# A fused feed-forward, recurrent-cell and feed-forward kernel: ScalarE's small instructions after the second half's tanh, and one copy for four transposed states

### What does this kernel compute?

```python
def step(S, inp):                      # for each batch and each of 8 heads
    k, v, q, beta = inp
    kn = k / (jnp.linalg.norm(k, axis=-1, keepdims=True) + 1e-06)
    retrieved = jnp.einsum('bhij,bhj->bhi', S, kn)
    delta = v - retrieved
    S = jnp.tanh(beta[..., None] * S + delta[..., None] * kn[..., None, :])
    Sq = jnp.einsum('bhij,bhj->bhi', S, q)
    out = Sq * jax.nn.silu(Sq)
    return (S, out)

x = x + 0.5 * ffn(layernorm(x))        # 64 experts, top 8 by affinity
x = x + attn(layernorm(x))             # xp = silu(x W_in), projections, the scan above, W_out
x = x + 0.5 * ffn(layernorm(x))
```

### What was edited?

The ScalarE background of slot 2t + 1 and the expert sums now stand behind the second half's tanh, ahead of the two `decayed` instructions. The two copies of a batch of four transposed states, in two steps, become one of 512 columns in the step of the earlier one, an even slot, still ahead of the second tanh; the semaphore counts follow. The takes go to odd slots of four neighbouring steps, one in each. The four query placements go from the end of pass k to odd slots of steps 1, 3, 5 and 7 of pass k + 1. Some slots of the router and of the cell's inputs move to odd ones as well.

```diff
--- before.py
+++ after.py
@@ -92,11 +92,11 @@
 XN, BIASED, MAX, REPLACE, CHOSEN, PICKED = (39, 40), 47, (51, 52), (55, 56), 59, 60
 TOTAL, SCALED, INVERSE, WEIGHTS = 63, 64, 67, (68, 71)
 ROUTE_DVE = (STATS, AGGR, EPS, XN, BIASED, MAX, REPLACE, CHOSEN, PICKED, TOTAL, SCALED, INVERSE, WEIGHTS)
-ROUTE_PE, ROUTE_ACT = (41, 44, 72), (42, 45, 73)
+ROUTE_PE, ROUTE_ACT = (41, 44, 72), (43, 45, 73)
 FIRST_ROUTE_DVE = ((112, 0), (113, 0), 114, (116, 0), 117, (118, 0), (119, 0), 120, 121, 122, 123, 124, (125, 0))
 FIRST_ROUTE_PE, FIRST_ROUTE_ACT = (115, 117, 125), (116, 118, 126)
 LAST_ROUTE_DVE = ((0, 31), (0, 32), 34, (0, 37), 43, (0, 44), (0, 45), 46, 47, 48, 49, 50, (0, 51))
-LAST_ROUTE_PE, LAST_ROUTE_ACT = (38, 40, 52), (40, 42, 53)
+LAST_ROUTE_PE, LAST_ROUTE_ACT = (38, 40, 52), (39, 41, 53)
 
 
 def route_slots(k):
@@ -118,9 +118,9 @@
     return 2 * (BATCH * b + BATCH + 1)
 
 
-def copies_at(b):
-
-    return 2 * (BATCH * b + BATCH + 3), 2 * (BATCH * b + BATCH + 5)
+def copy_at(b):
+
+    return 2 * (BATCH * b + BATCH + 3)
 
 
 def ask_at(b):
@@ -128,13 +128,13 @@
     return 2 * (BATCH * b + BATCH + 7)
 
 
-TAKES = ((82, 84, 85, 86), (18, 20, 21, 22))
-CELL_SILU, CELL_PRODUCT, CELL_MATMUL, CELL_SUM = (88, 24), (95, 27), 28, 29
+TAKES = ((81, 83, 85, 87), (17, 19, 21, 23))
+CELL_SILU, CELL_PRODUCT, CELL_MATMUL, CELL_SUM = (91, 25), (95, 27), 28, 29
 SUMS_AFTER = 39
 INPUTS_DVE = (83, 84, 87, 91, 103, 107, 108, 111)
 INPUTS_PE = (92, 94, 98, 102)
-INPUTS_ACT = (93, 97, 101, 105, 109, 113, 117)
-QUERIES_PE, QUERIES_ACT = 112, (118, 121, 122, 125)
+INPUTS_ACT = (93, 97, 101, 107, 111, 115, 119)
+QUERIES_PE, QUERIES_ACT = 112, (3, 7, 11, 15)
 PLACE_V = {2: ((1, 0), (1, 1))} | {STARTS[r] - 6 + 2 * b: ((r, b),) for r in range(2, NGRP) for b in range(B)}
 
 GD, GT, GA = 11, 3, 3
@@ -462,7 +462,7 @@
             def turn(j, b):
 
                 if j + b > 0:
-                    pe.wait_ge(turned_copied, 2 * (j * NBATCH + b))
+                    pe.wait_ge(turned_copied, j * NBATCH + b)
                 pe.wait_ge(s_done, j * 2 * STEPS + 2 * BATCH * (b + 1) + 2)
                 for i in range(BATCH):
                     ins = pe.transpose(turned_ps[:, P * i:P * i + P], SR[:, (b * BATCH + i) % RING, 2:130], IDENT[:])
@@ -474,7 +474,7 @@
                     pe.wait_ge(queries_placed, G * (j + 1))
                 if b % PER_HALF == 0 and j + b > 0:
                     pe.wait_ge(sq_taken, 4 * (2 * j + b // PER_HALF))
-                pe.wait_ge(turned_copied, 2 * (j * NBATCH + b + 1))
+                pe.wait_ge(turned_copied, j * NBATCH + b + 1)
                 for i in range(BATCH):
                     t = b * BATCH + i
                     ins = pe.matmul(asked_ps[:, 16 * (t % HALF):16 * (t % HALF) + 16], ST[:, b % 2, i, :],
@@ -581,12 +581,11 @@
                 act.activation(SQS[:, HALF * half:HALF * half + HALF, :], SQ[:, HALF * half:HALF * half + HALF, :],
                                ACT.Silu).then_inc(osilu_done, 1)
 
-            def turned_copy(j, b, half):
+            def turned_copy(j, b):
                 act.wait_ge(turned, j * NBATCH + b + 1)
-                if half == 0 and j * NBATCH + b >= 2:
+                if j * NBATCH + b >= 2:
                     act.wait_ge(asked, j * NBATCH + b - 1)
-                act.copy(ST[:, b % 2, 2 * half:2 * half + 2, :].rearrange("p i m -> p (i m)"),
-                         turned_ps[:, 256 * half:256 * half + 256]).then_inc(turned_copied, 1)
+                act.copy(ST[:, b % 2, :, :].rearrange("p i m -> p (i m)"), turned_ps[:]).then_inc(turned_copied, 1)
 
             def place_queries(j, g):
 
@@ -653,9 +652,8 @@
             def background(k, slot):
                 for j in (k - 1, k - 2):
                     for b in range(NBATCH):
-                        for half in range(2):
-                            if there(j) and 2 * STEPS * k + slot == absolute(j, copies_at(b)[half]):
-                                turned_copy(j, b, half)
+                        if there(j) and 2 * STEPS * k + slot == absolute(j, copy_at(b)):
+                            turned_copy(j, b)
                 for s in range(4):
                     if there(k - 1) and slot == TAKES[0][s]:
                         take(k - 1, 0, s)
@@ -681,8 +679,8 @@
                     if there(k) and slot == INPUTS_ACT[n]:
                         cell_inputs(k, n + 1)
                 for g in range(G):
-                    if there(k) and slot == QUERIES_ACT[g]:
-                        place_queries(k, g)
+                    if there(k - 1) and slot == QUERIES_ACT[g]:
+                        place_queries(k - 1, g)
 
             def iteration(k):
                 if k == 1:
@@ -694,16 +692,16 @@
                     if there(k - 1):
                         new_state(k - 1, t, 0)
                     background(k, 2 * t)
-                    background(k, 2 * t + 1)
                     j, after = (k - 1, t + 1) if t + 1 < STEPS else (k, 0)
                     if there(k - 1):
                         new_state(k - 1, t, 1)
+                    background(k, 2 * t + 1)
+                    for p in (k, k + 1):
+                        if ffns(p) and sums_after(p) == (k, t):
+                            sums(p)
                     if there(k - 1) and there(j):
                         for hh in range(2):
                             decayed(j, after, hh)
-                    for p in (k, k + 1):
-                        if ffns(p) and sums_after(p) == (k, t):
-                            sums(p)
                     if there(k - 1) and t in PLACE_V:
                         for r, b in PLACE_V[t]:
                             place_v(k - 1, r, b)
```

### What did one profiled run look like?

The page is one execution under the profiler, slowest core; times in us unless marked ns, Lnnn a source line. Parts: engine busy times, 40 slices in busy tenths (PEclk is TensorE's granted clock), DMA queues, the critical chain, the costliest instruction groups (busy, mean ns, idle before and its releaser), DMA issues.

```text
span 1654.7 us, 40618 instructions
## 1 busy us (share of the span) xinstructions
PE 1337.8 (81%) x8252; PEld 1153.9 (70%) x8252; DVE 1492.4 (90%) x14446; ACT 1437.8 (87%) x5827; POOL 50.4 (3%) x60
## 2 busy tenths in 40 slices
PE   6778888888888888788878888888888888878777
PEld 6677776676667667667766766676677667667666
DVE  4799999999999998999999999999999999998883
ACT  3698898999989998898999989899998999988882
POOL 0000000000000000000000000000000000000000
PEclk9787699999999999999999999999999999998797
DMA  5404022040401304040040404004050310404000
GB/s 130 110 3 110 1 57 56 5 110 5 109 2 40 74 5 110 5 99 12 19 95 5 110 4 94 18 14 100 5 109 1 81 34 7 106 4 109 3 4 2
DMA packets 43500, 81.28 MB, mean 49 GB/s; under 512 B 23856, under 2 KB 32880, under 8 KB 37104
## 3 DMA queue, kind: packets, MB, share of 16 engines
q1 hardware_dynamic: 43248, 78.67, 21.4%
HBM read 75.43 MB, written 3.21 MB: 48 GB/s over the span
## 4 chain that ended last, share of the span: by engine, by line
DVE 58%; ACT 17%; PE 13%; issue 11%; POOL 0%; ACTq 0%; DVEq 0%; POOLq 0%
DVE PR L894 20%; DVE UU L913 12%; DVE WT L907 8%; DVE HG L852 7%; DVE QS L902 5%; ACT SR L651 4%; ACT QS L644 4%; PE up L408 3%; DVE DEL L894 2%; PE acc_ps L429 2%; ACT ST L588 2%; PE up L409 2%; ACT HS L552 2%; ACT SQ L576 2%; ACT QBLK L600 1%
## 5 line engine op out<-in xcount | busy, mean ns | idle before, releaser
L894 DVE CUSTOM_DVE_ANT_0 PR<-SR,KB 128x33 f32<-128x33 f32 x4096 | 618.9, 188 | 83.8 <-ACT SR L651 77.6
L651 ACT ACTIVATE SR<-UU 128x64 f32<-128x64 f32 x2048 | 525.3, 257 | 73.3 <-DVE UU L913 34.0
L644 ACT ACTIVATE QS<-SR,BN 128x32 f32<-128x32 f32 x2048 | 553.4, 318 | 34.0
L408 PE MATMUL up<-XT,WU 128*128 128x256 f32 (+1 forms) x1152 | 371.4, 406 | 206.2 <-DVE HG L852 202.4
L913 DVE TENSOR_TENSOR UU<-QS,WT 128x64 f32<-128x64 f32 x2048 | 447.6, 219 | 9.2 <-DVE WT L907 0.4
L907 DVE TENSOR_TENSOR WT<-KB,DEL 128x64 f32<-128x64 f32 x2048 | 444.9, 217 | 1.0
L408 PEld LDWEIGHTS up<-XT,WU 128*128 128x128 f32 x1152 | 185.1, 202 | 284.6 <-DVE HG L852 278.5
L429 PE MATMUL acc_ps<-WD,HG 128*128 128x128 f32 x2048 | 342.8, 284 | 9.8 <-DVE HG L852 8.4
L429 PEld LDWEIGHTS acc_ps<-WD,HG 128*128 128x128 f32 x2048 | 320.2, 199 | 38.5 <-DVE HG L852 16.7
L894 DVE DVE_READ_ACCUMULATOR2_ANT DEL<- 128x1 f32 x4096 | 333.7, 81 | 0.5 <-issue 0.5
L409 PE MATMUL up<-CT,SEL 128*128 128x256 f32 (+1 forms) x1152 | 324.3, 365 | 0.0
(11 more groups left out here) (100 smaller groups left out, 642.7 us busy)
## 6 DMA issues: line engine op xcount, KB each, us to landing
KB<-key_rows SPq DMA_DIRECT2D x192, 264.0 KB, 9.7
KB<-key_rows SPq DMA_DIRECT2D x64, 198.0 KB, 3.7
KB<-key_rows SPq DMA_DIRECT2D x64, 66.0 KB, 2.0
key_rows<-KT SPq DMA_DIRECT2D x32, 66.0 KB, 2.2
WU<-in_w_up SPq DMA_DIRECT2D x4, 512.0 KB, 6.6
WD<-in_w_down SPq DMA_DIRECT2D x4, 512.0 KB, 7.1
XX<-in_x SPq DMA_DIRECT2D x32, 32.0 KB, 2.1
out_y<-X1OUT SPq DMA_DIRECT2D x32, 32.0 KB, 1.9
```

What stands on the lines that cost most here:

```text
L408: pe.matmul(to[:, cols], WU[:, e, :, :], XT[p % 2][:, both, :], start=True, stop=True)
L644: ins = act.activation(QS[:, 1, :, hh], half_of(SR, (t - 1) % RING, 1).rearrange("p (j g) -> p g j", g=2)[:, hh, :], ACT.Identity, scale=B ...
L651: act.activation(half_of(SR, t % RING, h), UU[:, h, :, :].rearrange("p j g -> p (j g)"), ACT.Tanh).then_inc(s_done, 1)
L894: ins = dve.tensor_tensor_reduce(PR[:, g, :], rows_of(SR, (t - 1) % RING, h)[:, hh, :], rows_of(KB, t, h)[:, hh, :], 1.0, 0.0, ALU.mult, A ...
```

### How fast was the old version?

| What | Before |
|---|---|
| time, median of 3 runs | 1654.99 us (1654.23 to 1656.16) |
| the profiled execution: its time, its span | 1656.54 us, 1654.7 us |
| VectorE (DVE) busy | 1492.4 us, 90% of the span |
| ScalarE (ACT) busy | 1437.8 us, 87% |
| TensorE (PE) busy | 1337.8 us, 81% |
| `turned_copy` (ST, line 588) | 512 instructions of 256 columns, 355 ns each, 181.6 us busy |
| `take` (SQ, line 576) | 128 instructions, 255 ns each |
| `place_queries` (QBLK, line 600) | 64 instructions, 465 ns each |
| chain that ended last | DVE 58%, ACT 17%, PE 13%, issue 11% |

### Faster or slower?

Change in run time: -1.6%.

The changed kernel takes 1629.11 us (median of 4 runs, 1627.93 to 1629.96) beside 1655.58 us for the kernel before: a ratio of 0.9841, with a 95% interval of 0.9824 to 0.9858, so 26.5 us faster. The span of its profiled execution is 1628.1 us.

What follows compares the result with a forecast made beforehand. The prediction took the scan to bound the kernel, with VectorE almost without a gap except in waits for the second half's tanh. A 24 us gain less 10 us for the joined copy gave 14 us faster, 1641 us, range 1618 to 1664.

Steps and rivals of the forecast that it cites:

- the place where VectorE stops: VectorE stops mostly where the second half's tanh comes late: 77.6 us in all, 4.9 us in each of 16 tiles.
- The first term: Second tanh passing ScalarE's small instructions gains 2.9 us a tile: takes 1.4, queries 0.8, router, inputs and neighbouring steps about 0.7.
- The gain of the order: Over 16 tiles: 2.9 us a tile gained at the second tanh, less 1.4 for late decay, leaves 1.5, 24 us.
- the 1.4 us of the forecast: Where a take, query placement or input meets the long copy, second-half decay ends too late for the subtraction: 1.4 us a tile.
- The cost of the joined copy: Copy ahead of the tanh about 0.16 us longer; 0.05 us stalls VectorE in 13 quiet copies a tile, 10 us over 16 tiles.
- The strongest way to the other side: Every long copy delays VectorE by its full 0.16 us, 33 us in all: 9 us loss, 1664 us; chance of slower 0.23.
- the freed steps: Steps losing the second copy gain almost nothing: the tanh starts when its input has just come and the copy is nearly over.

### Why the time came inside the range, with the gain and the copy's cost both too small

The forecast was 1641 us, 14 us faster, from three terms: 2.9 us a tile gained by letting the second tanh pass ScalarE's small instructions, 1.4 us a tile lost again because ScalarE's decay comes late where such an instruction meets the long copy (24 us gained over 16 tiles from these two), and 10 us lost where the joined copy delays the tanh in the other, quiet steps. The kernel took 1629.11 us, 26.5 us faster. The direction was right, and so was the place where VectorE stops. The first term was far too small, the second had the right size from the wrong place, and the third left out what the joined copy does to the tanh in the crowded steps. The errors cancelled in good part; that the time came inside the range is partly luck.

**The main cause.** VectorE and ScalarE hand the two halves of the state to each other, and in the traces each runs its instructions in the order in which they stand. With the small ones of ScalarE (takes, query placements, router and input work) behind the second tanh and the copies left as they were, the kernel fell from 1656.27 to 1595.92 us (60.4 us). The joined copy then takes back 33.2 us: with two copies instead of one, all else as changed, the kernel took 1595.92 instead of 1629.11 us. What was measured is the difference of these two, to 0.7 us. Order and slots need each other: the new order with the old slots gained 20.6 us, and the new slots with the old order, beside the joined copy, 7.0 us.

**Where VectorE stops: right.** The forecast put the loss in the waits for the second tanh, 77.6 us. In the changed kernel they are 14.3 us, and 76.3 us when only the order is undone.

**The gain of the order, 24 us forecast: too small.** By the lengths of the steps (from one first-half tanh to the next, medians over 13 tiles, tiles 2 to 14), before against the new order and slots with two copies, a tile gains 1.30 us at the takes (steps 9 to 12 and 40 to 44), 1.69 us in the steps which lost the query placements (58 to 63) and 1.17 us at the router, the inputs and elsewhere (0.48 + 0.59 + 0.10). It gives back 0.54 us where the placements now stand (steps 1 to 8). The net is 3.62 us, where 1.5 was forecast.

VectorE runs the same instructions in the same order in all these kernels, so the time from one start to the next tells which of them comes earlier or later. By means over these tiles, with step 14 left out, the product that waits for the second tanh comes 4.82 us a tile earlier with the new order and slots and two copies. The forecast had 2.9 us for this, and this is the term that failed most: it was counted from VectorE's idle time in two stretches of 5 us, 0.7 us each time at the takes and 0.8 us at the placements, with 0.7 us for the rest, while the waits of 77.6 us that it set out from are 4.9 us a tile.

The subtraction that waits for the decay comes 1.24 us a tile later with two copies and 1.33 us later in the changed kernel. So the 1.4 us of the forecast, given without a row, had about the right size, but the wrong place: it was to come where a small instruction meets the long copy, and nearly all of it is there with the short copies. The small instructions ahead of the decay are enough for it. (The list of VectorE's waits shows less, 11.3 and 14.2 us over the whole span, as it leaves out the shortest ones.)

The two profiled executions are 59.7 us apart. In sum tiles 2 to 14 became 53.9 us shorter: 44.4 us in the steps without 14, and 9.5 us in step 14, where drops of TensorE's clock that the kernel before has (last section) do not occur with two copies. Another 5.8 us lie outside these tiles.

**The cost of the joined copy, 10 us forecast: too small.** The forecast took 0.16 us more for 256 more columns, from a tanh of 128 and a copy of 256 columns; the trace has 0.215 us (570 against 355 ns). The Trainium skill, "ScalarE: Activation LUTs", section "What ACT_TABLE_LOAD costs", states one element per lane and cycle at 1.2 GHz for an ACTIVATE, 0.833 ns a column, from which I estimate 213 ns for 256 columns. The trace of these copies agrees.

The forecast let only 0.05 us of it reach VectorE in each of 13 quiet steps, since it took most of the 0.12 us from the end of the tanh to the next product for the handover. In step 35 of tile 3 of the changed kernel the product starts 0.03 us after the end of the tanh (392.54 + 0.26 to 392.83), so the handover needs no more; but the tanh there comes 0.20 us later than with two copies, and about 0.10 us reach VectorE. In two quiet steps that carry the copy, 31 and 35, the step grew by 0.10 us each (2.96 against 2.75 us for the two), in 19, 27 and 51 by nothing, in 23, 47 and 63 by 0.08 to 0.15 us. The nine quiet steps come to 0.60 us a tile, near the 0.65 of the forecast.

What it did not count are the crowded steps: 3 and 7 with a placement, 11 and 43 with a take, 55 and 59 with an input grew by 0.97 us a tile together (0.22 us each at a take), and 39, with the expert sums, by 0.20 us. It is the tanh that costs there too and not the decay: over a tile the joined copy brings the product that waits for the tanh 1.22 us later, and the subtraction that waits for the decay 0.09 us. All steps but 14 come to 1.66 us a tile by medians. The profiled executions with one copy and with two are 33.1 us apart. In sum tiles 2 to 14 became 27.9 us longer: 19.2 us in the steps without 14, and 8.7 us in step 14 by the drops of the clock, which no term of the forecast had; another 5.2 us lie outside these tiles.

The strongest way to the other side was put at 33 us of cost from every long copy in full. The copy cost 33.2 us in the changed kernel, but by these other parts, so that the figure agrees is chance. The forecast of a loss did not follow, because the gain was 60 and not 24 us. In the old order the joined copy cost 20.1 us.

**Why the freed steps gave nothing back: right.** With the second copy gone, steps such as 13, 17 and 33 changed by under 0.01 us. In step 35 of tile 3 of the kernel with two copies the short copy lies in the time in which ScalarE waits for the subtraction of the second half: 0.35 us long, it holds ScalarE for only 0.27 us (387.13 to 387.40), while the input of the tanh came at 387.37 (its subtraction started at 387.15 and took 0.22 us). The long one holds it for 0.46 us and is 0.2 us too long for that gap. So the copies fell from 181.6 to 145.8 us busy, and the kernel became slower by them. The Trainium skill, "Perfetto Trace Analysis", section "Optimizing Scalar/DVE Operations", says that breaking up instructions may let work be completed sooner if ScalarE is not saturated but makes other engines wait. This case's runs agree: with ScalarE 86% busy, two copies instead of one took 33.2 us off.

**Moving the joined copy behind the tanh does not hide it.** That version took 1648.02 us, 18.9 us more. The tanh then ran early (VectorE's wait for it 8.2 us), but the decay and the next step's first tanh came late (wait for the decay 46.5 us). In step 35 of tile 3 the lengths were 1.29 us with the short copy, 1.41 us with the long one ahead of the tanh and 1.50 us with it behind.

### What carries over to other kernels?

Where two engines hand a short chain back and forth in order, first place the side work so that the instruction that the other engine waits for never stands behind it, and do that for all of it: moved in part only, it gave a third of the gain. Price an instruction in such a ring by the gap it fits in and not by its busy time: a copy of 0.35 us that fitted the gap could be taken out of its step without making the step shorter, and the one of 0.57 us that did not fit made the kernel 33 us slower, though it saved 36 us of the engine's work. When a change has two parts with opposite signs, measure each alone, since a forecast of their difference can look right with both sizes wrong.

### What did the runs show of TensorE's clock?

In some tiles step 14 takes 2.6 to 2.9 us, where in the others it takes 1.5 to 1.6 us before and 1.46 us in the changed kernel. Stretches of 2 us in tile 7 of the changed kernel (busy us and instructions of PE, PEld, DVE, ACT and POOL, then the granted clock and the DMA):

```profile
736.00:738.00 2.00, 1.25 (x8) 0.98 (x6) 1.55 (x15) 1.93 (x8) 0.00 (x0) 1.00 0.00 0
...
740.00:742.00 2.00, 2.00 (x11) 1.95 (x11) 2.00 (x19) 1.78 (x8) 0.00 (x0) 0.56 0.00 0
742.00:744.00 2.00, 2.00 (x10) 1.88 (x10) 1.29 (x14) 0.81 (x5) 0.00 (x0) 0.59 0.04 12
```

The same steps of tile 7 with two copies:

```profile
723.70:725.70 2.00, 1.51 (x8) 1.21 (x8) 1.68 (x20) 1.93 (x9) 0.00 (x0) 1.00 0.02 4
...
727.70:729.70 2.00, 2.00 (x17) 1.77 (x16) 2.00 (x19) 1.94 (x10) 0.00 (x0) 1.00 0.00 0
```

After a stretch in which TensorE was partly idle (1.25, then 1.59 of 2 us busy), its clock fell to the lower of its levels, 1.2 instead of 2.4 GHz, for most of 4 us. The timeline of the changed kernel shows what that does in step 14:

```profile
741.94 1.06 PE L487 MATMUL gate_ps<-WO,CO 128*128 128x128 f32 x4
...
743.47 0.27 ACT L568 COPY XX<-gate_ps 128x128 f32<-128x128 f32 x1 [1.12 <-PE gate_ps L488]
```

and of the kernel with two copies:

```profile
728.99 0.61 PE L487 MATMUL gate_ps<-WO,CO 128*128 128x128 f32 x4
```

Four products that take 0.61 us at full clock took 1.06 us, and the copy of the cell's output, which ScalarE runs in order ahead of the decay, waited 1.12 us for TensorE; VectorE is busy for only 1.29 of those last 2 us. This happened in 6 of 13 tiles before, in 7 after (8.8 us in all, by the lengths of steps 14 above the shortest) and in none with two copies and the new order, so about 9 of the 33.2 us between these two profiled executions lie here. That the joined copy causes the drops is not shown: the kernel before has two copies and has them too. With two copies TensorE was only a little busier ahead of it (1.51, then 1.57 of 2 us). What sets the drop off, and why it comes in some tiles only, stays open.
